# PSUM banks by a table shared by two rows, gates in 8 columns spread by DMA, modulation in six steps

### What does this kernel compute?

```python
mod = (_silu(L0_c) @ L0_wmod).reshape(L0_c.shape[0], 6, 1, -1)
sa, ca, ga, sb, cb, gb = (mod[:, 0], mod[:, 1], mod[:, 2], mod[:, 3], mod[:, 4], mod[:, 5])
ga = (2 * (ga >= 0) - 1) * jnp.maximum(jnp.abs(ga), 0.25)
gb = (2 * (gb >= 0) - 1) * jnp.maximum(jnp.abs(gb), 0.25)
h = _layernorm(x, axis=-1) * (1 + ca) + sa
x = x + ga * _L0_attn_ref(h, ...)
h = _layernorm(x, axis=-1) * (1 + cb) + sb
x = x + gb * _L0_ffn_ref(h, ...)

# attention: 16 heads, 64 channels, segments of 64 positions (8 in a row)
gate = jax.nn.sigmoid(betas)                      # (1, 16, 1, 64)
def step(carry, seg):
    mem, z = carry
    q, k, v = seg
    sq = jax.nn.elu(q) + 1.0
    sk = jax.nn.elu(k) + 1.0
    z = z + sk.sum(axis=-2, keepdims=True)
    scores = jnp.einsum('bhsd,bhtd->bhst', q, k) * scale
    att_dot = jnp.einsum('bhst,bhtv->bhsv', jax.nn.softmax(scores, axis=-1), v)
    att_mem = jnp.einsum('bhsd,bhdv->bhsv', sq, mem) / jnp.einsum('bhsd,bhdv->bhsv', sq, z)
    mem = mem + jnp.einsum('bhsd,bhsv->bhdv', sk, v)
    att = gate * att_mem + (1.0 - gate) * att_dot
    return ((mem, z), att.reshape(B, SEG, H * DV) @ Wout.T)

# feed-forward, two layers: qkv projection, l2norm, rotary, attention over windows of 64,
# x + o @ wo, shifted layer norm, gelu gating, x + h @ w2 + b2
```

### What does the change do?

- The eight banks belong to both rows. `TILE_BANKS` has one digit for each tile, in the order in which TensorE begins the tiles of both rows; a tile waits for the reader of the tile before it in its bank, whichever row that tile belonged to. A pair that is read in one operation, which now includes the last one (`out`), has to stand in an even bank and the one behind it.
- The turns of all five engines are new (the digits are left out below).
- `betas` are loaded as 128x8. ScalarE and VectorE compute the gate and one minus it on 8 columns; one DMA stores both to `shares_d` in DRAM, four DMAs spread the one over GATE and two the other over KEEP. `bet` and `betg` are gone.
- The late modulation takes six operations, the two gains together.

```diff
-def place_tiles(order):
-
-    plan, last, slot = {}, {}, 0
-    for u, t in enumerate(order):
-        if t[0] == "A":
-            if t[1] in PAIRED and t[-1] == 0:
-                slot += slot % 2
-            bank = slot % ROW_BANKS
-            slot += 1
-        else:
-            bank = f_lane(*t[1:])
-        plan[t] = (u, bank, last.get(bank))
-        last[bank] = t
-    return plan
...
+def paired(t):
+    return t[0] == "A" and t[1] in PAIRED or t[1] == "out"
+
+
+def tile_places():
+
+    streams = [iter([[]] + tiles()) for tiles in (projection_tiles, attention_tiles, output_tiles, memory_tiles) for b in range(B)]
+    order = []
     for s in PE_TURNS:
-        if int(s) % B == b:
-            out += next(streams[int(s) // B], [])
-    for rest in streams:
+        order += [(int(s) % B, t) for t in next(streams[int(s)], [])]
+    for s, rest in enumerate(streams):
         for tiles in rest:
-            out += tiles
-    return out
-
-
-def f_lane(kind, *t):
-
-    if kind in ("k", "v"):
-        return 0
-    if kind in ("S", "PT", "qkT"):
-        return 1 + t[2]
-    if kind in ("g", "a"):
-        return (2 * t[1] + (kind == "a") + 2) % 3
-    if kind == "out":
-        return 1 + t[1]
-    if kind == "w2":
-        return 2 + t[1]
-    return {"q": 3, "fT": 3, "OT": 3, "O": 3, "wo": 1, "ln": 2, "lnT": 1}[kind]
-
-
-ROW_BANKS = 4
+            order += [(s % B, t) for t in tiles]
+    places, last = [], {}
+    for (b, t), digit in zip(order, TILE_BANKS):
+        bank = int(digit)
+        if paired(t):
+            assert bank % 2 == t[-1] and (t[-1] == 0 or places[-1][2] == bank - 1)
+        places.append((b, t, bank, last.get(bank)))
+        last[bank] = (b, t)
+    assert len(places) == len(order)
+    return places
+
+
+BANKS = 8
 PAIRED = ("S", "A2", "A1", "MEM")
...
+TILE_BANKS = (
+    "0012301023410310243672012014530672301672016762706731456730145067132045367124530134510123672304123502"
...
-        plan = [place_tiles(tile_order(b)) for b in range(B)]
+        shares_d = nc.dram_tensor("shares_d", (2, 2, H * DK // 2), F32, kind="Internal").ap()
+        plan = [{} for b in range(B)]
+        for b, t, at, before in tile_places():
+            plan[b][t] = (len(plan[b]), at, before)
         begun = {("F", "q", 0, 0): ("A", "eq"), ("F", "k", 0, 0): ("A", "ek")}
-        row_bank = lambda b, t: ROW_BANKS * b + plan[b][begun.get(t, t)][1]
+        row_bank = lambda b, t: plan[b][begun.get(t, t)][1]
...
         def free(b, t):
-            s, count = read_by(*plan[b][t][2])
-            return s.of(b, count)
+            other, before = plan[b][t][2]
+            s, count = read_by(*before)
+            return s.of(other, count)
...
-        load_gate = [(betg[:, :, :].rearrange("p a d -> p (a d)"), beta_cols), (bet.rearrange("p h d -> p (h d)"), beta_rows)]
...
+            sp.dma_start(beta[:, :], betas).then_inc(s_load_gate, 16)
...
             def weights():
 
+                yield
+                sp.wait_ge(s_shares, 1)
+                sp.dma_start(shares_d.rearrange("w z (p k) -> (z p) w k", k=BC), shares[:, :, :]).then_inc(s_shares, 16)
+                yield
+                sp.wait_ge(s_shares, 1 + 16)
+                sp.wait_ge(*a_tile(0, "v", 0, 0))
+                for m in range(4):
+                    sp.dma_start(GATE[m * P // 4:(m + 1) * P // 4, :, :].rearrange("p a d -> p (a d)"),
+                                 shares_d[0, :, m * 2 * DK:(m + 1) * 2 * DK].partition_broadcast(P // ZQ // 2)).then_inc(s_gate, 16)
+                for z in range(2):
+                    sp.dma_start(KEEP[half_rows(z), :, :].rearrange("p h d -> p (h d)"), shares_d[1, z].partition_broadcast(64))\
+                        .then_inc(s_keep, 16)
...
-                    dve.wait_ge(s_gate, 1)
+                    dve.wait_ge(s_gate, 16 * 4)
...
-            def gate():
-                yield
-                dve.wait_ge(s_setup_act, 2)
-                link(v.tensor_scalar(GATE[:, :, :], GATE[:, :, :], 1.0, None, ALU.add))
-                v.reciprocal(GATE[:, :, :], GATE[:, :, :]).then_inc(s_gate, 1)
+            dve.wait_ge(s_setup_act, 2)
+            link(v.tensor_scalar(beta[:, :], beta[:, :], 1.0, None, ALU.add))
+            link(v.reciprocal(shares[:, 0, :], beta[:, :]))
+            v.tensor_scalar(shares[:, 1, :], shares[:, 0, :], -1.0, 1.0, ALU.mult, ALU.add).then_inc(s_shares, 1)
 
             def modulation():
                 yield
-                for j in range(2, 6):
-                    src = raw[:, (j - 2) * B:(j - 1) * B]
-                    if j == 3:
-                        link(v.tensor_copy(MOD[:, :, j], src))
-                    elif j == 4:
-                        link(v.tensor_scalar(MOD[:, :, j], src, 1.0, None, ALU.add))
-                    else:
-                        link(v.tensor_scalar(gsg[:, :], src, 0.0, 2.0, ALU.is_ge, ALU.mult))
-                        link(v.tensor_scalar(gsg[:, :], gsg[:, :], -1.0, None, ALU.add))
-                        link(v.tensor_scalar(gab[:, :], src, -1.0, 0.25, ALU.mult, ALU.max))
-                        link(v.tensor_tensor(gab[:, :], src, gab[:, :], ALU.max))
-                        last = v.tensor_tensor(MOD[:, :, j], gab[:, :], gsg[:, :], ALU.mult)
-                        if j == 2:
-                            link(last)
-                last.then_inc(s_mod, 1)
-
-            def keep():
-                yield
-                dve.wait_ge(s_setup_act, 3)
-                link(v.tensor_scalar(bet, bet, 1.0, None, ALU.add))
-                link(v.reciprocal(bet, bet))
-                v.tensor_scalar(KEEP[:, :, :], bet, -1.0, 1.0, ALU.mult, ALU.add).then_inc(s_keep, 1)
+                late = raw[:, :].rearrange("p (j b) -> p j b", b=B)
+                gains, size, sign = late[:, 0:4:3, :], gab[:, :].rearrange("p (j b) -> p j b", b=B), gsg[:, :].rearrange("p (j b) -> p j b", b=B)
+                v.tensor_scalar(sign, gains, 0.0, 2.0, ALU.is_ge, ALU.mult).then_inc(s_setup, 1)
+                v.tensor_scalar(size, gains, -1.0, 0.25, ALU.mult, ALU.max).then_inc(s_setup, 1)
+                v.tensor_copy(MOD[:, :, 3], late[:, 1, :]).then_inc(s_setup, 1)
+                step[0] += 3
+                link(v.tensor_scalar(MOD[:, :, 4], late[:, 2, :], 1.0, None, ALU.add))
+                link(v.tensor_tensor(size, gains, size, ALU.max))
+                v.scalar_tensor_tensor(out=MOD[:, :, 2:6:3].rearrange("p b j -> p j b"), in0=sign, scalar=-1.0, in1=size,
+                                       op0=ALU.add, op1=ALU.mult).then_inc(s_mod, 1)
...
-            def gates():
-                yield
-                act.wait_ge(s_load_gate, 16 * len(load_gate))
-                f(GATE[:, :, :], betg[:, :, :], ACT.Exp, scale=-1.0).then_inc(s_setup_act, 1)
-                yield
-                f(bet, bet, ACT.Exp, scale=-1.0).then_inc(s_setup_act, 1)
+            act.wait_ge(s_load_gate, 16)
+            f(beta[:, :], beta[:, :], ACT.Exp, scale=-1.0).then_inc(s_setup_act, 1)
...
-                    pool.wait_ge(s_keep, 1)
+                    pool.wait_ge(s_keep, 16 * 2)
```

More of the change, by code:

```diff
@@ L182, in memory_tiles @@
     return [[("A", "MEM", n, z) for z in range(2)] for n in range(NSEG - 1)]
-def tile_order(b):
-    streams = [iter([[]] + tiles()) for tiles in (projection_tiles, attention_tiles, output_tiles, memory_tiles)]
-    out = []
+def paired(t):
[3 more added lines that the diff above has]
+    order = []
     for s in PE_TURNS:
-        if int(s) % B == b:
-            out += next(streams[int(s) // B], [])
-    for rest in streams:
+        order += [(int(s) % B, t) for t in next(streams[int(s)], [])]
+    for s, rest in enumerate(streams):
         for tiles in rest:
-            out += tiles
-    return out
-def f_lane(kind, *t):
-    if kind in ("k", "v"):
-        return 0
-    if kind in ("S", "PT", "qkT"):
-        return 1 + t[2]
-    if kind in ("g", "a"):
-        return (2 * t[1] + (kind == "a") + 2) % 3
-    if kind == "out":
-        return 1 + t[1]
-    if kind == "w2":
-        return 2 + t[1]
-    return {"q": 3, "fT": 3, "OT": 3, "O": 3, "wo": 1, "ln": 2, "lnT": 1}[kind]
-ROW_BANKS = 4
+            order += [(s % B, t) for t in tiles]
[9 more added lines that the diff above has]
+BANKS = 8
 PAIRED = ("S", "A2", "A1", "MEM")
@@ L217 @@
 POOL_STREAMS = 4 * B + 1
+TILE_BANKS = (
+    "0012301023410310243672012014530672301672016762706731456730145067132045367124530134510123672304123502"
+    "4534567321456723012301672301342167402543016745672102314536745670154670134250126401246750136701452301"
+    "6702674532367401564704567124562012470501263102304621304174253613541201320721035401307541613013076034"
+    "1061340710210602101601212101010123457657465475012130415716240732032715624272025725732136512351721345"
+    "134720127312734104623647210363011237230101001010234501032032012304670123")
@@ L221 @@
 SP_TURNS = (
-    "0201100142012001323424302113443404104234414442413030023122112333001011021011203101031010110102423111"
```

(86 more changed lines are left out.)

### What does the profiler show before the change?

One profiled execution on the slowest core, in us unless ns is written; L12 is line 12 of the kernel. 1 busy time (PEld: TensorE's weight loads), 2 busy tenths in 40 slices (PEclk: granted clock), 3 DMA queues, 4 the chain that ended last, 5 costly groups with the idle time before them and its releaser, 6 DMA issues.

```text
span 378.9 us, 12863 instructions; the slowest of 8 cores (370.6 to 378.9 us)
## 1 busy us (share of the span) xinstructions
PE 329.6 (87%) x5266; PEld 226.7 (60%) x5266; DVE 271.2 (72%) x566; ACT 219.2 (58%) x463; POOL 160.5 (42%) x201
## 2 busy tenths in 40 slices
PE   8799885988979987897998997797969999988795
PEld 3478573866866865675665676453324567664343
DVE  4419873656776899959898985635658888865846
ACT  2297756676457565345568877433446778783320
POOL 0000500808393574777887663000158997700000
PEclk9899999999998999699999999989999999999999
DMA  6952638366824241101022010000002211000001
GB/s 169 269 170 62 133 86 269 89 148 177 195 76 102 97 96 29 37 30 32 0 58 59 12 36 16 2 0 0 3 0 57 58 25 35 16 17 3 0 0 57
DMA packets 33129, 25.71 MB, mean 68 GB/s; under 512 B 21168, under 2 KB 28720, under 8 KB 32944
## 3 DMA queue, kind: packets, MB, share of 16 engines
q1 hardware_dynamic: 33072, 24.89, 25.1%
HBM read 15.91 MB, written 5.24 MB: 56 GB/s over the span
## 4 chain that ended last, share of the span: by engine, by line
PE 49%; issue 19%; DVE 15%; ACT 6%; POOL 6%; DMA 2%; SPq 1%; DVEq 0%; POOLq 0%; ACTq 0%
PE banks L635 6%; ACT rowmem L1513 5%; PE banks L839 5%; PE banks L648 4%; PE banks L893 4%; PE banks L785 3%; PE banks L849 3%; PE banks L881 3%; DMA early<-in_wv 2%; PE banks L869 2%; POOL rowmem L586 2%; PE banks L931 2%; PE banks L911 2%; PE banks L710 2%; PE banks L744 2%
## 5 line engine op out<-in xcount | busy, mean ns | idle before, releaser
L1513 ACT ACTIVATE rowmem<-banks 128x512 f32<-128x512 f32 x194 | 117.5, 639 | 78.8 <-PE banks L775 15.1
L1513 ACT ACTIVATE rowmem<-banks,nb,rs 128x128 f32<-128x128 f32 x128 | 48.4, 477 | 8.6 <-DVE nb L1286 8.3
L839 PE MATMUL banks<-WQKV,rowmem 128*128 128x512 f32 x88 | 45.4, 609 | 5.3 <-ACT rowmem L1513 2.9
L1824 POOL TENSOR_TENSOR rowmem<-rowmem,ROT 128x1024 f32<-128x1024 f32 x16 | 37.8, 2363 | 11.0 <-DVE rowmem L1273 11.0
L1513 ACT ACTIVATE rowmem<-rowmem 128x512 f32<-128x512 f32 x61 | 37.3, 630 | 8.0 <-DVE rowmem L1145 5.9
L1770 POOL TENSOR_TENSOR rowmem<-rowmem,KEEP 128x512 f32<-128x512 f32 x16 | 22.1, 1390 | 39.9 <-DVE KEEP L1439 37.8
L586 POOL TENSOR_TENSOR rowmem<-early 128x512 f32<-128x512 f32 x16 | 20.3, 1271 | 43.4 <-DVE early L1251 43.4
L635 PE MATMUL banks<-rowmem,early 128*64 128x64 f32 x1024 | 35.2, 225 | 2.3 <-issue 2.2
L635 PEld LDWEIGHTS banks<-rowmem,early 128*64 128x64 f32 x1024 | 32.2, 139 | 7.7 <-issue 6.5
L1790 POOL TENSOR_TENSOR rowmem<-rowmem 128x512 f32<-128x512 f32 x14 | 18.2, 1302 | 34.6 <-DVE rowmem L1170 30.8
L1782 POOL TENSOR_TENSOR rowmem<-rowmem 128x512 f32<-128x512 f32 x14 | 18.3, 1309 | 23.6 <-PE banks L744 21.0
(11 more groups left out here) (138 smaller groups left out, 649.2 us busy)
## 6 DMA issues: line engine op xcount, KB each, us to landing
v_d<-rowmem SPq DMA_DIRECT2D x8, 512.0 KB, 4.1
rowmem<-v_d SPq DMA_DIRECT2D x32, 128.0 KB, 3.5
rowmem<-rowmem SPq DMA_DIRECT2D x28, 130.0 KB, 2.3
rowmem<-gz_d SPq DMA_DIRECT2D x28, 128.0 KB, 3.3
WQKV<-in_wqkv SPq DMA_DIRECT2D x2, 768.0 KB, 6.6
early<-in_wout SPq DMA_DIRECT2D x2, 512.0 KB, 10.6
W<-in_w SPq DMA_DIRECT2D x1, 682.0 KB, 5.2
X<-in_x SPq DMA_DIRECT2D x2, 256.0 KB, 5.5
```

Source lines behind the costliest of these rows:

```text
L839: mm(tile[:, :], RS[b][:, t * P:(t + 1) * P], WQKV[:, l, w * INNER:(w + 1) * INNER], start=True, stop=True).then_inc(ready[b], 1)
L1513: return nc.scalar.activation(o, i, func, **kw)
L1824: g_.tensor_tensor(kab[b], kh[b].unsqueeze(1).broadcast_to([P, 2, LH, DH]), ROT[:, l, 2:4, t, :].unsqueeze(2).broadcast_to([P, 2, LH, DH]) ...
```

### How long did it take before?

| | before |
|---|---|
| median of two runs | 394.54 us |
| the two runs | 380.43, 408.65 us |
| the profiled execution's own time | 381.14 us |
| its span, slowest core | 378.9 us |
| spans of the eight cores | 370.6 to 378.9 us |
| TensorE busy | 329.6 us, 87% |
| TensorE weight loads busy | 226.7 us, 60% |
| VectorE busy | 271.2 us, 72% |
| ScalarE busy | 219.2 us, 58% |
| GpSimd busy | 160.5 us, 42% |
| DMA | 25.71 MB in 33129 packets |

### What happened to the run time?

The edit saved 3.6% of the run time.

The kernel after the change took 367.85 us in the median (364.83 to 371.15, 11 runs), the one before 386.51 us over all of its runs and 379.71 us at its lowest. The ratio is 0.9641, with a 95% interval of 0.960 to 0.9683, which is 13.7 us of the 381 us that the kernel before takes in most runs. (The median of before holds executions in which the cores of one die ran at a lower clock; the ratio leaves those out.)

What follows compares the result with a forecast made beforehand. TensorE, busy 329.57 of 379 us, was taken to bound most of the program. From 380.4 us, 3 for VectorE work and 5 for banks and turns came off, 1.5 for ties was added: 374.0 us, range 365.0 to 384.0.

Steps and rivals of the forecast that it cites:

- the outcome held to be the likeliest, within 2%: Whole kernel: a time within 2% of before, chance 0.46, against 0.42 for faster by over 2%.
- Early VectorE work: Gate computation on 8 columns and six late modulation operations instead of twelve: 3 us less on the end's path.
- The sum of VectorE work taken out: Early gate computation: two reciprocals, a subtraction and two additions give way to three 8-column operations, about 4.1 us less.
- the 3.35 us reciprocal over 128x512: Early gate computation: not in the chain of waits, as TensorE was 19.83 of 20.00 us busy while it ran.
- The modulation: Late modulation, twelve operations become six: in the chain of waits with 1.30 and 1.20 us.
- The DMA hops: Spreading the gates through DRAM: off the chain of waits if KEEP lands before 38.20 us.
- TensorE's work stays: TensorE, whole program: no matmul disappears, so its 329.57 us of work stays.
- Sharing the banks: Bank table with its new turns: fills a tenth of TensorE's 49.4 us idle time, about 5 us less.
- new ties between the rows: Shared banks: waits that tie one row to the other's readers, 1.5 us more.
- New turns: Engine orders: counted together with the bank table in one term of about 5 us less.
- The way in which it might have become slower: Shared banks: tiles wait for the other row's reader, two stretches of 3.7 us, about 388 us; slower by over 2%: 0.12.

### Why the forecast of 374.0 us held and came out 6 us high

**The main cause of the measured outcome** is that both rows share all eight PSUM banks, each tile going to one whose reader is done early. With such a bank table alone, old turns and old gates kept, the kernel took 372.45 us, ratio 0.9749 (0.9699 to 0.98): 9.6 us less than before. The gates in 8 columns and the six-step modulation alone gave 377.15 us, ratio 0.9917: 3.2 us. The two make 12.8 us, and the whole change measured 13.7 us on one chip and 11.8 us on another, so the new turns add nothing that could be told from zero.

The forecast of 374.0 us lies 6 us above the measured time, inside its range of 365 to 384 us. The gain forecast was 6.4 us and the measured one 13.7 us, and the outcome held to be the likeliest, within 2%, did not come.

**Early VectorE work: 3 us forecast, 3.2 us measured.** The size was right, the way it was argued only in part. The sum of VectorE work taken out, 4.1 us, leaves out the two additions that it names (0.42 and 0.22 us in the trace before), so it is about 4.8 us. It was said that the 3.35 us reciprocal over 128x512 lay off the path, since TensorE was busy then. In the old order the trace bears this out: by 41.7 us VectorE had caught up, and waited itself for TensorE.

```profile
41.72 0.21 DVE L1167 RECIPROCAL recA<-banks 128x8 f32<-128x8 f32 x1 [0.56 <-PE banks L725]
```

In the new order it does not hold. When the old gates alone, computed over 128x128 and 128x512, were put back into the changed kernel, it took 372.03 us, the first attention (up to the last product that reads the memory) took 3.6 us longer, the reciprocal held up ScalarE for 3.93 us, and TensorE stood for 2.57 us right behind it, waiting for a copy out of a bank. The modulation stayed new in that run and had no part in it.

The modulation was said to lie on the path with 1.30 and 1.20 us. It did lie there, but these two steps work on 128x2 values, and the ten others of the twelve take 0.16 to 0.17 us. On the slowest core the two long ones run just while GpSimd runs two products (VectorE first, then GpSimd):

```profile
43.98 1.29 DVE L1423 TENSOR_SCALAR MOD<-raw 128x2 f32<-128x2 f32 x1
45.30 1.19 DVE L1425 TENSOR_SCALAR gsg<-raw 128x2 f32<-128x2 f32 x1
...
43.97 1.27 POOL L1782 TENSOR_TENSOR rowmem<-rowmem 128x512 f32<-128x512 f32 x1 [2.65 <-DMA rowmem<-gz_d]
45.20 1.26 POOL L1770 TENSOR_TENSOR rowmem<-rowmem,KEEP 128x512 f32<-128x512 f32 x1
```

So most of the 2.5 us that was counted is not the price of the modulation but of meeting GpSimd. On every core before the change, two of the twelve steps are long in this way, and not the same two. After the change GpSimd runs no product beside the modulation, and on every core all six steps take 0.16 to 0.17 us. The right size of the term is in part luck. What the modulation is worth by itself was not measured.

**The DMA hops: off the path, as forecast.** KEEP is there at about 26 us, and GpSimd's first product waits until 32.21 us for the values instead.

**TensorE's work stays: right, nearly.** It is 329.57 us before and 327.73 us after on the slowest core, and 328.3 and 325.2 us on the median core, with the granted clock up from 0.98 to 0.99. These 3 us were in no term of the sum.

**Sharing the banks: 5 us forecast, less 1.5 us for new ties between the rows, 9.6 us measured.** This is the term that was mis-sized. It was set at a tenth of the 49.4 us of TensorE's idle time, with no count behind it. The trace of before had a count: the times of its semaphores show 9.6 to 11.7 us, on each core, in which nothing but the bank kept TensorE from its next tile. After the change it is 3.5 to 4.3 us. The 1.5 us for ties was of the right size: of what is left, 2.2 us is waiting for the other row's reader, which could not happen before. But the waits for a reader of the same row fell from 11.0 to 1.4 us.

The count is a guide and no more. When each tile took the best bank of its own row's four (new gates, old turns), the waits for the bank alone fell by 5 us and the time by 1.8 us, while the waits for data alone rose by 8 us. With the shared table alone, bank waits fell by 9 us and all waits of TensorE by 4.5 us, while the time fell by 9.6 us: about 2 us of the difference is TensorE's busy time (328.3 us before, 326.2 us then, medians over the cores). The other 3 us are not explained by this count, which is of the median core where the time is of the slowest. What sharing adds to a free choice is slack in the first attention, where the median core reached the end 6.7 us earlier with shared banks and not at all earlier with chosen ones; about 4 us of the 6.7 us is waits.

**New turns: counted in the same term, measured near zero.** In the feed-forward part, behind the first attention, they gain 3.8 us over a kernel with the old turns, shared banks and new gates, and the first attention is 5.6 us longer with them; that kernel's ratio, 0.9744, has an interval of 0.9629 to 0.9858, which holds that of the whole change. All waits together are 2.6 us less, but TensorE's own busy time and its idle time that no engine ended are more, for a reason that stays open.

**The way in which it might have become slower**, a tile held up by the other row's reader where real durations differ from those of the table, did not come about in any size: such waits sum to 2.2 us, and the largest left on a core is a query projection of row 1 that waits 1.0 us for one of row 0.

### What carries over to other kernels?

Where several streams share an in-order engine that reads PSUM, give out the banks by which reader is done first, over all streams, rather than by rotation within each; a table made from one trace of the old kernel, with no new order at all, was worth 9.6 us of 381. Before forecasting it, count from the semaphores how long the bank alone holds TensorE, and how long the data alone do, and take the count as a sign of where to look: here 9 us of bank waits taken away came back in part as 13 us of data waits in place of 7.5 us in which both had been missing. And do small per-channel work on the small shape and let DMA spread it: the 3.35 us reciprocal became 0.20 us. And where a tiny operation stands in a chain with over 1 us, look at what the other engines do at that moment before counting its removal as a gain.

### What had not been expected of the hardware

- A late read costs most when it stands behind a wait for a third engine: a copy out of a bank stood two operations behind a wait of 2.92 us for GpSimd and started 0.37 us after it ended, and TensorE lost 2.58 us though its data had been there for 14 us.
- A VectorE step on 128x2 values that takes 0.17 us took over 1.1 us where it ran beside a GpSimd product over 128x512. Before the change this holds on all eight cores: two of the twelve steps took 1.14 to 1.29 us, not the same two on every core, always while GpSimd ran two products. The case does not show how the two engines get in each other's way.
- An 8 KB store to DRAM at 15.7 us, beside the last weight loads, took 4.1 us to land, while the 16 KB spread from there took 2.0 us.
- A reciprocal over 128x512 takes VectorE 3.35 us, where an addition over the same shape takes 0.43 us.
- 320 KB less of early loads did not bring the first weights sooner: they landed in 7.2 to 9.5 us before and in 8.0 to 10.0 us after, on cores 0, 3 and 5.
